# Weight loads of the second expert stage in six parts, two in flight

## The edit

Every load of the expert loop in the second expert stage (experts 4 to 31) is now issued in six parts: the four blocks of 128 rows of gate and up, the upper 128 rows of down, and the last 64 rows of down (two DMAs, as before). Even parts count on one semaphore and odd parts on the other, and a part is issued only when the part two before it has landed, so that at most two are in flight. When all parts of an expert have landed, SyncE tells ScalarE, and only then turns to the next expert. The loads of experts 0 to 3 and the first expert stage (R = 2) are as before.

```diff
+            def load_in_parts(self, sp, e, s):
+
+                a, b, rest = self.w_in[0], self.w_in[1], self.I - P
+                even, odd = 48 * e - 64, 64 * e - 128
+
+                def rows(c):
+                    sp.dma_start(self.gur[:, s, c, :], self.wgu[e, c * P:(c + 1) * P, :]).then_inc(self.w_in[c % 2], 16)
+
+                def after(there, n):
+                    sp.wait_ge(there, n)
+                    sp.sem_inc(go_sp, 1)
+                rows(0)
+                rows(1)
+                after(a, even + 16)
+                rows(2)
+                after(b, odd + 16)
+                rows(3)
+                after(a, even + 32)
+                sp.dma_start(self.dr[:, s, 0, :], self.wd[e, 0:P, :]).then_inc(a, 16)
+                after(b, odd + 32)
+                sp.dma_start(self.dr[0:rest, s, 1, :], self.wd[e, P:self.I, :]).then_inc(b, 16)
+                sp.dma_start(self.dr[P - rest:P, s, 1, :], self.wd[e, P:self.I, :]).then_inc(b, 16)
+                after(a, even + 48)
+                sp.wait_ge(b, odd + 64)
+                sp.sem_inc(self.w_there, 1)
+
             def sp(self, sp):
 
                 R = self.R
                 if R == 4:
                     self.landed(sp, R - 2, R // 2)
+                    self.landed(sp, R - 1, R // 2)
                     sp.wait_ge(self.x_full, 3 + self.CR)
                 with sp.Fori(1, self.E // R) as it:
                     for s in range(R):
@@ -1281,11 +1308,10 @@
                         if R == 2:
                             sp.wait_ge(self.w_in[0], 16 * self.NLD * e)
                             sp.sem_inc(go_sp, 1)
-                        self.load(sp, e, s)
-                        if R == 4:
-                            self.landed(sp, s + 1, 2 * it + (s + 1) // 2)
-                if R == 4:
-                    self.landed(sp, 1, self.E // 2)
+                        if R == 2:
+                            self.load(sp, e, s)
+                        else:
+                            self.load_in_parts(sp, e, s)
```

## The program it belongs to

```python
def _L1_ffn_ref(x, gate_w, w_gate, w_up, w_down):      # E = 32, I = 192, H = 512
    xt = x.reshape(-1, H)                               # 1024 tokens
    routing_weights = jax.nn.softmax((xt @ gate_w.T).astype(jnp.float32), axis=-1)
    top_w, top_idx = jax.lax.top_k(routing_weights, 8)
    full_w = jnp.zeros_like(routing_weights).at[rows, top_idx].set(top_w)
    full_w = full_w / jnp.clip(full_w.sum(axis=-1, keepdims=True), 1e-09, None)
    g = jax.nn.silu(jnp.einsum('th,ehi->eti', xt, w_gate))
    u = jnp.einsum('th,ehi->eti', xt, w_up)
    y = jnp.einsum('eti,eih->eth', g * u, w_down)
    return jnp.einsum('eth,te->th', y, full_w).reshape(B, S, H)
x = x + _L1_ffn_ref(_layernorm(x), ...)
```

## Baseline

| | us |
|---|---|
| time, median of 3 runs | 908.06 (907.57 to 909.14) |
| time of the profiled execution | 915.26 |
| span of the profiled execution | 913.5 |
| TensorE busy (matmuls) | 793.0, 87% |
| VectorE busy | 561.5, 61% |
| ScalarE busy | 514.0, 56% |
| GpSimd busy | 428.3, 47% |
| chain that ended last | PE 53%, DMA 14%, DVE 13%, issue 10%, ACT 5% |
| matmuls of the second expert stage on loaded weights | from 546.9 to 892.5 |

### One profiled run, no edit

One profiled execution on the slowest core, in us unless ns is written; L12 is line 12 of the kernel. 1 busy time (PEld: TensorE's weight loads), 2 busy tenths in 40 slices (PEclk: granted clock), 3 DMA queues, 4 the chain that ended last, 5 costly groups with the idle time before them and its releaser, 6 DMA issues.

```text
span 913.5 us, 19482 instructions
## 1 busy us (share of the span) xinstructions
PE 793.0 (87%) x5266; PEld 435.9 (48%) x5267; DVE 561.5 (61%) x1598; ACT 514.0 (56%) x778; POOL 428.3 (47%) x355
## 2 busy tenths in 40 slices
PE   6899999999946998988899548998888898999895
PEld 3344445555424554444455235555545455555552
DVE  6643445555555475577888654665566665657575
ACT  6542234444544776423555426777677776677760
POOL 4692000210013676330176753666656576667762
PEclk9999999999967999998999759999999999999998
DMA  9651200200114787693121127997798898988767
GB/s 326 243 161 70 81 35 24 47 24 25 44 29 141 225 236 178 131 337 117 46 72 49 38 65 213 260 243 217 188 255 226 252 251 207 257 222 242 143 92 278
DMA packets 85842, 143.74 MB, mean 157 GB/s; under 512 B 19461, under 2 KB 36101, under 8 KB 85792
## 3 DMA queue, kind: packets, MB, share of 16 engines
q1 hardware_dynamic: 58880, 93.49, 31.1%
q0 software_dynamic: 24320, 49.45, 24.8%
q10 hardware_dynamic: 2592, 0.19, 0.2%
HBM read 106.25 MB, written 41.28 MB: 161 GB/s over the span
## 4 chain that ended last, share of the span: by engine, by line
PE 53%; DMA 14%; DVE 13%; issue 10%; ACT 5%; DVEq 2%; ACTq 2%; POOL 1%; POOLq 0%; SPq 0%
PE pst L199 38%; PE pst L1436 5%; DMA x_rows<-xT,row_no 5%; DMA x_rows<-mid,row_no 4%; DMA mid<-moe_normalised_rows,row_no 3%; PE pst L1491 2%; PE pst L553 2%; PE pst L1409 2%; ACT big L1304 2%; DMA big<-in_L_ffn_wo_dram 1%; DVE big L1311 1%; PE pst L1424 1%; ACT mid L1499 1%; DVE mid L1588 1%; PE pst L1079 1%
## 5 line engine op out<-in xcount | busy, mean ns | idle before, releaser
L199 PE MATMUL pst<-big,mid 128*128 (+1 forms) x1392 | 275.7, 349 | 17.9 <-ACT mid L1499 14.1
L199 PEld LDWEIGHTS pst<-big,mid 128*128 128x128 f16 x1392 | 133.8, 99 | 125.4 <-issue 31.4
L1120 POOL DMA_INDIRECT moe_tokens_of_experts<-token_no,small x70 | 71.9, 1027 | 247.3 <-DVE small L1205 229.1
L1436 PE MATMUL pst<-big,mid 128*128 x520 | 128.4, 379 | 0.1
L1499 ACT ACTIVATE mid<-pst 128x1024 f16<-128x1024 f16 x100 | 102.4, 1024 | 25.7 <-PE pst L1409 23.3
L1690 POOL DMA_INDIRECT x_rows<-mid,row_no x48 | 90.0, 1875 | 56.3 <-DMA x_rows<-xT,row_no 26.7
L1690 POOL DMA_INDIRECT x_rows<-xT,row_no x46 | 82.0, 1783 | 57.3 <-DMA x_rows<-mid,row_no 18.0
L1588 DVE SCALAR_TENSOR_TENSOR mid<-pst,small,mid 128x192 f32<-128x192 f32 (+1 forms) x100 | 42.7, 427 | 104.0 <-ACT mid L1505 103.4
L199 PE MATMUL pst<-ctxN,mid 128*128 128x512 f16 x384 | 88.2, 386 | 0.0
L1309 DVE TENSOR_TENSOR big<-big (+2 forms) x40 | 74.6, 1865 | 9.2 <-issue 9.2
L1680 POOL DMA_INDIRECT mid<-moe_normalised_rows,row_no x52 | 56.5, 1087 | 41.2 <-DVE row_no L1571 17.1
(11 more groups left out here) (243 smaller groups left out, 1270.4 us busy)
## 6 DMA issues: line engine op xcount, KB each, us to landing
big<-in_L_ffn_w_gate_dram SPq DMA_DIRECT2D x32, 768.0 KB
big<-in_L_ffn_wi_dram SPq DMA_DIRECT2D x8, 1024.0 KB, 6.4
big<-in_L_ffn_w_down_dram SPq DMA_DIRECT2D x32, 256.0 KB
big<-in_L_ffn_w_down_dram SPq DMA_DIRECT2D x64, 128.0 KB
moe_normalised_rows<-xn SPq DMA_DIRECT2D x18, 256.0 KB, 2.0
mid<-in_ctx_dram SPq DMA_DIRECT2D x16, 256.0 KB, 5.1
big<-in_ctx_turned_dram SPq DMA_DIRECT2D x16, 256.0 KB, 6.4
x_rows<-big SPq DMA_DIRECT2D x16, 256.0 KB, 3.0
```

The lines of the kernel that those rows point to most:

```text
L199: last = nc.tensor.matmul(dst, stationary(a, c), moving(b, c), start=(k == 0), stop=(k == 3 * len(parts) - 1))
L1120: nc.gpsimd.indirect_dma_start(out=self.tab_d[:, :], out_offset=bass.IndirectOffsetOnAxis(ap=self.addr[j % 2][:, k:k + 1], axis=0), in_=to ...
L1436: last = nc.tensor.matmul(bank(6 + p), hT[:, k, :], self.d[:, s, h, c, :], start=(q == 0), stop=(q == len(seq) - 1))
```

## Measured

The edit cost 7.8% of the run time.

The changed kernel takes 978.31 us (median of 4 runs, 974.63 to 984.1), where the kernel before took 907.82 us beside it: a ratio of 1.0781, 95% interval 1.0723 to 1.0838, 70 us slower. The profiled execution took 984.1 us, with a span of 982.4 us against 913.5 us. Of the extra 68.9 us, 66 us lie in the second expert stage, between the first and the last split of an expert; the other 3 us lie before it, where the two kernels are the same. Ratios and intervals leave out two slow runs that the medians of the experiments include, one of three parts in flight (939.3 us) and one of the kernel before (916.53 us), so a ratio isn't always the quotient of the two medians.

The account below looks back on a forecast made before the run. It took no engine as full and scatters, lengthened by weight loads, to limit the second expert stage's tiles. Of about 10 us of idle to gain it counted on 4 us, for 904 us, range 892 to 919 us.

Parts of the forecast that it names:

- The step that failed: Second expert stage: a load in parts fits the 10.4 us between load starts, 12 us at worst if gathers hold it up.
- the bursts of weights: Second expert stage: weight transfers, 4.1 us of engine time per load, lengthen scatters less if spread over the 10.4 us.
- The 9.61 us that it gave a scatter during loads: Second expert stage: a scatter on the chain takes 9.61 us during weight loads, 4.78 and 4.81 us after them.
- Relief: Second expert stage: shorter scatters shrink the 10% idle of 320 us by about 10 us at best; 4 us counted on.
- SyncE's 7.0 us of waiting for a free slot per expert: SyncE's load queue: 7.0 of the 10.4 us between load starts go to slot waits, 190.2 us in 27.
- the way to slower: Expert loads: three rounds of two parts, 10.2 us alone, perhaps 12 us with gathers, ending near 920 us; slower has chance 0.32.
- the 10.2 us of the estimate: A load in parts alone: three rounds, each 1.4 us of engine time plus some 2 us landing delay.
- some 400 KB: Expert loads: the change keeps at most some 400 KB of weights in flight instead of 1.28 MB.
- The forecast's own arithmetic: Over 28 loads, 12 us against 10.4 us gives 45 us of delay; three slots ahead absorb about 31 us.

## Review

### Why the prediction was wrong

The forecast was 904 us, a little faster; the kernel took 978.31 us, 70 us more than before. The step that failed: it took the load in parts to fit into the 10.4 us that the stage has for an expert, and at the worst to last 12 us. It lasted 13.8 us. The main cause: with at most two parts in flight a load takes three landings one behind the other, 13.8 us against the 10.4 us in which an expert is used up, so the ring of four slots runs empty and ScalarE, and TensorE behind it, wait for weights. With the waits between the parts taken out, and all the rest of the change left in, the kernel took 905.51 us, 1.0005 times the time before (0.9973 to 1.0037).

- **What bounds the stage.** The forecast held the bursts of weights to be what lengthens scatters, and scatters to be what keeps TensorE at 33 to 37 us of 40. The 9.61 us that it gave a scatter during loads was the longest on the chain of waits; the others that the chain lists in the stretch of the loads took 5.81 to 9.19 us. Relief did come: GpSimd waited 34.6 us for scatters to land before (18.0 + 16.6, 550 to 840 us) and 1.6 us after, though at a slower pace of tiles. Median gathers landed in 6.7 us before and in 4.9 us after (560 to 840 us), though the two figures are of gathers into two different tiles. It bought nothing that can be seen, since by then the loads set the pace. At the old pace relief brought nothing measurable either: with six parts and no wait between them, GpSimd waited 15.6 us for scatters (8.0 + 7.6), less than half of before, and the kernel took 1.0005 times the time. Each sum of waits is of one profiled execution. The waits of GpSimd (total us, times, longest us), before, after the change, and with no wait between the parts:

```profile
POOL x_rows L1690 <- DMA x_rows<-mid,row_no: 18.0, 8, 4.3
POOL x_rows L1690 <- DMA x_rows<-xT,row_no: 16.6, 8, 4.0
```

```profile
POOL x_rows L1716 <- DMA x_rows<-xT,row_no: 1.6, 1, 1.6
```

```profile
POOL x_rows L1712 <- DMA x_rows<-xT,row_no: 8.0, 4, 3.2
POOL x_rows L1712 <- DMA x_rows<-mid,row_no: 7.6, 4, 3.7
```

- **The room for a load.** The forecast read SyncE's 7.0 us of waiting for a free slot per expert as time that a slower load could use. This is why it took the slower load to fit, and the reading was wrong. For most of that time the load issued last was still on its way: in the trace before, for the 12 of 28 loads that can be told from the next one, the last packet ended 8.0 us after the first issue in the mean, so that some 2 us of the 10.4 us were free. In the run with all six parts in flight and each expert waited for, a load filled nearly the whole 10.39 us from start to start: SyncE waited 4.2 us in all for slots.
- **The length of a load in parts.** The forecast named this as the way to slower: three rounds of 3.4 us, 10.2 us alone, 12 us with gathers in the way, ending near 920 us. This mechanism was the right one; the forecast gave slower a chance of 0.32, and sized it too small. Three rounds last 13.8 us, 4.6 us each. Alone, at the end of the kernel, the same six parts took 8.6 us, below the 10.2 us of the estimate; so it was the share of the neighbours that was mis-sized, 5.2 us measured where 1.8 us were allowed. The forecast's "some 400 KB" in flight is also a little low: the last two parts, both of down, are 256 KB each, 512 KB together.
- **From the load to the end.** The forecast's own arithmetic then holds. 27 spacings of 3.4 us more, 92 us, and a first load that starts 3.0 us later, which the change doesn't act on, put the start of the last load 95 us later (832.68 before, 927.39 after); the experts loaded ahead give back 26 us. The rows of the splits, before and after, show it (columns: duration ns min/median/max, first and last start us, forms):

```profile
L1300 ACT ACTIVATE big<-big x32: 1468/1483/1503, 528.5 to 874.3; - x31, 128x1536 f16<-128x1536 f32 x1
```

```profile
L1326 ACT ACTIVATE big<-big x32: 1467/1483/1502, 531.6 to 943.4; - x31, 128x1536 f16<-128x1536 f32 x1
```

  The last expert's split begins 69.1 us later (943.4 - 874.3), and the span is 68.9 us longer. Before, the last load was issued 41.6 us ahead of its split; now 16.0 us, little more than the load itself takes.
- **More bytes in flight.** With three of the six parts in flight the loads came 11.68 us apart and the kernel took 1.0238 times the time before; with two parts of twice the size in flight, 11.34 us and 1.0173. Spacing and time go together in all five kernels: 10.40 and 10.39 us without loss, 11.34, 11.68 and 13.80 us with 1.7%, 2.4% and 7.8%. The intervals of 1.7% and 2.4% overlap.
- **The price of a landing.** A part of 192 KB landed in 2.4 us alone, and the 768 KB of gate and up, one transfer of four at once, in 4.7 us. The Trainium skill, "DMA: Bandwidth & Descriptors", section "Anatomy of one DMA — SWDGE (gpsimd) path", fits a transfer as about 2.0 us plus bytes over 436 GB/s, a fit for transfers that GpSimd issues; the estimate worked out from it is 2.45 us for a part, which the 2.4 us here agrees with, though SyncE issued it. For the 768 KB the same estimate is 3.8 us, and the 4.7 us measured, with three transfers of down in flight beside it, are above it. The Trainium skill, "DMA: Bandwidth & Descriptors", section "Latency and other measured facts", says that the access latency of HBM rises under load, and the fixed part of a transfer with it; two landings in the stage, of at least 4.61 and 5.42 us, are in line with that, but no run here separates it from waiting behind the packets of gathers and scatters.

What stays open: how the 5.2 us per load that the neighbours add divide between gathers, scatters and HBM; it was not tried.

### What to carry to other kernels

A cap on the transfers in flight sets a rate: the bytes in flight over the time of one landing. Take that time from the busy stage, not from an idle queue, multiply it by the number of rounds, and set it against the time between two uses of the buffer; here 3 x 4.6 us stood against 10.4 us. And an issuing queue that waits for a free slot doesn't show that the load has room: measure from the first issue to the last landing.

### What the runs showed of the hardware

The waits also cost TensorE its clock. Over 560 to 880 us the granted clock was 0.99 before and 0.93 after, and the busy time of its matmuls over the whole kernel rose from 793.0 to 811.4 us for the same 5266 instructions. Around one wait it can be read directly, in the windows from 740 us on and in the timeline of TensorE:

```profile
740.00:743.00 3.00, 2.90 (x10) 1.47 (x11) 2.55 (x6) 1.90 (x4) 1.14 (x1) 0.50 0.46 131
743.00:746.00 3.00, 3.00 (x22) 1.83 (x21) 2.86 (x11) 1.16 (x3) 2.32 (x2) 0.78 0.87 191
```

```profile
725.47 2.12 PE L199 MATMUL pst<-big,mid 128*128 x12 [1.82 <-ACT mid L1525]
...
740.10 4.02 PE L199 MATMUL pst<-big,mid 128*128 x12 [6.67 <-ACT mid L1525]
```

After 6.67 us without work the granted clock is 0.50, the lower of its two levels (1.2 GHz), and the twelve matmuls of a tile's gate and up take 4.02 us; the twelve of an earlier tile, at 725.47 us in the same trace, took 2.12 us, with the granted clock at 1.00 from 723 to 728 us. It isn't added to the 69 us above, which the spacing of the loads accounts for by itself: where the loads set the pace, slower matmuls fall into time in which TensorE would wait for the next load anyway. That is argued from the sum, and no run isolates it.
